# Modulated convolution stack: stores by partition half, a compact operand copy, interleaved PSUM products

## What was changed

Three things are changed. A store takes one half of the partitions, that is two neighbouring samples, with the channel as the outermost dimension, where it took all partitions and two samples that lie two apart; the last quad is stored in four pieces of one sample each. ScalarE copies every fourth position of the input to a dense tile `x3`, and product a2 reads that tile; buffers of `xin` are now released by the copy. The two halves of the products bc2, bc1 and bc3 are written to alternate columns of PSUM instead of one behind the other, and `s_sb`, `e_sb` and the views of the last VectorE step follow that order.

```diff
--- before.py
+++ after.py
@@ -112,6 +112,7 @@
         d_sb = sb("d_sb", [P, 2, 2, ND])
         dd_sb = sb("dd_sb", [P, 2, 2, 2, NI])
         dx_sb = bufs(sb, "dx_sb", 2, [P, 2, 2, NI])
+        x3 = sb("x3", [P, 2, NI])
 
         A_sb = bufs(sb, "A_sb", 2, [P, 2, K, C])
         R_sb = bufs(sb, "R_sb", 2, [P, 2, NR, C])
@@ -121,8 +122,8 @@
         di_sb = sb("di_sb", [P, 2, C])
 
         t_sb = bufs(sb, "t_sb", 2, [P, 2, NQ])
-        s_sb = sb("s_sb", [P, 2, 2, NQ])
-        e_sb = sb("e_sb", [P, 2, 2, 2, NQ])
+        s_sb = sb("s_sb", [P, 2, NQ, 2])
+        e_sb = sb("e_sb", [P, 2, 2, NQ, 2])
         ot = bufs(sb, "ot", NO_T, [P, 2, L])
 
         p_c = bufs(ps, "p_c", 2, [P, 2, 512])
@@ -166,6 +167,7 @@
         d_made = sem("d_made")
         dd_made = sem("dd_made")
         dx_made = sem("dx_made")
+        x3_made = sem("x3_made")
         a2_done = sem("a2_done")
         bc2_done = sem("bc2_done")
         a13_done = sem("a13_done")
@@ -350,19 +352,26 @@
             sp.dma_start(wn[:], weights.rearrange("l o i k -> o l i k")).then_inc(w_loaded, 16)
 
             def load(q, j):
-                wait(sp, a2_done, q - NX + 1)
+                wait(sp, x3_made, q - NX + 1)
                 wait(sp, d_made, q - NX + 1)
                 wait(sp, dx_made, q - NX + 1)
                 b = 4 * q + 2 * j
                 sp.dma_start(xin[q % NX][:, j, PADL:PADL + L], x[b:b + 2].rearrange("a c l -> (a c) l"))\
                     .then_inc(x_loaded[q % NX], 16)
 
-            def store(q, i):
+            def store(q, j):
+                sp.wait_ge(y02_made, 2 * q + 2)
+                sp.wait_ge(y13_made, 2 * q + 2)
+                sp.wait_ge(edge_put, q + 1)
+                b = 4 * q + 2 * j
+                sp.dma_start(out[b:b + 2].rearrange("i c l -> c i l"), ot[q % NO_T][j * C:(j + 1) * C])\
+                    .then_inc(stored[q % NO_T], 16)
+
+            def store_sample(q, i, j):
                 sp.wait_ge(y02_made, 2 * q + i + 1)
                 sp.wait_ge(y13_made, 2 * q + i + 1)
                 sp.wait_ge(edge_put, q + 1)
-                b = 4 * q + i
-                sp.dma_start(out[b:b + 3:2], ot[q % NO_T][:, i]).then_inc(stored[q % NO_T], 16)
+                sp.dma_start(out[4 * q + 2 * j + i], ot[q % NO_T][j * C:(j + 1) * C, i]).then_inc(stored[q % NO_T], 16)
 
             for q in range(2):
                 for j in range(2):
@@ -377,11 +386,15 @@
                     sp.wait_ge(a2_done, q + 1)
                     for j in range(2):
                         load(q + 3, j)
-                for r in (range(LATE + 1) if q == LATE else range(q, q + 1) if q > LATE else ()):
-                    for i in range(2):
-                        store(r, i)
+                for r in (range(LATE + 1) if q == LATE else range(q, q + 1) if LATE < q < QUADS - 1 else ()):
+                    for j in range(2):
+                        store(r, j)
+            for i in range(2):
+                for j in range(2):
+                    store_sample(QUADS - 1, i, j)
             for s in range(NO_T):
-                sp.wait_ge(stored[s], 32 * len(range(s, QUADS, NO_T)))
+                n = len(range(s, QUADS, NO_T))
+                sp.wait_ge(stored[s], 32 * n + (32 if s == (QUADS - 1) % NO_T else 0))
 
         @block.tensor
         def _(pe):
@@ -511,33 +524,37 @@
                                         H_sb[rows, i, NH - 1], start=True, stop=True, skip_group_check=True)
                 ins.then_inc(T_done, 1)
 
-            def part(q, bank, c0, blocks, moving):
+            def part(q, bank, blocks, moving):
 
                 for n, blk in enumerate(blocks):
                     for i in range(2):
                         rows = slice(i * C, (i + 1) * C)
                         for j in range(2):
-                            ins = pe.matmul(bank[j * C:(j + 1) * C, i, c0:c0 + NQ], Tw[q % NW][rows, blk, j, :],
+                            ins = pe.matmul(bank[j * C:(j + 1) * C, i], Tw[q % NW][rows, blk, j, :],
                                             moving(rows, j, n), start=(n == 0), stop=(n == len(blocks) - 1),
                                             skip_group_check=True)
                 return ins
 
+            def parity(bank, h):
+                return bank[:, :, h::2]
+
+            def half(bank, h):
+                return bank[:, :, h * NQ:(h + 1) * NQ]
+
             def product_a2(q):
                 bank = p_c[q % 2]
                 pe.wait_ge(T_sums, 3 * (q + 1))
-                pe.wait_ge(x_loaded[q % NX], 32 * (q // NX + 1))
                 wait(pe, y02_made, 2 * q)
-                a = xin[q % NX]
-                part(q, bank, 0, (B_SS, B_SS + 1, 0),
-                     lambda rows, j, n: a[rows, j, 3 + 4 * n:3 + 4 * n + 4 * NQ - 3:4]).then_inc(a2_done, 1)
+                pe.wait_ge(x3_made, q + 1)
+                part(q, bank[:, :, 0:NQ], (B_SS, B_SS + 1, 0), lambda rows, j, n: x3[rows, j, n:n + NQ]).then_inc(a2_done, 1)
 
             def product_bc2(q):
                 bank = p_c[(q + 1) % 2]
                 pe.wait_ge(dx_made, q + 1)
                 wait(pe, y13_made, 2 * q)
                 a = dx_sb[q % 2]
-                part(q, bank, 0, (B_S, B_S + 2, 0), lambda rows, j, n: a[rows, j, 0, n:n + NQ])
-                part(q, bank, NQ, (B_S + 1, B_S + 3), lambda rows, j, n: a[rows, j, 1, n:n + NQ]).then_inc(bc2_done, 1)
+                part(q, parity(bank, 0), (B_S, B_S + 2, 0), lambda rows, j, n: a[rows, j, 0, n:n + NQ])
+                part(q, parity(bank, 1), (B_S + 1, B_S + 3), lambda rows, j, n: a[rows, j, 1, n:n + NQ]).then_inc(bc2_done, 1)
 
             def product_a13(q):
                 bank = p_c[q % 2]
@@ -547,21 +564,21 @@
                 def odd(of):
                     return lambda rows, j, n: d_sb[rows, j, of, 1 + 2 * n:1 + 2 * n + 2 * NQ - 1:2]
 
-                part(q, bank, 0, (B_U, B_U + 2, 0), odd(0))
-                part(q, bank, NQ, (B_U + 1, B_U + 3), odd(1)).then_inc(a13_done, 1)
+                part(q, half(bank, 0), (B_U, B_U + 2, 0), odd(0))
+                part(q, half(bank, 1), (B_U + 1, B_U + 3), odd(1)).then_inc(a13_done, 1)
 
             def product_bc1(q):
                 bank = p_c[(q + 1) % 2]
                 pe.wait_ge(dd_made, q + 1)
                 pe.wait_ge(s_made, 2 * (q + 1))
-                part(q, bank, 0, (8, 4, 0), lambda rows, j, n: dd_sb[rows, j, 0, 0, n:n + NQ])
-                part(q, bank, NQ, (6, 2), lambda rows, j, n: dd_sb[rows, j, 0, 1, n:n + NQ]).then_inc(bc1_done, 1)
+                part(q, parity(bank, 0), (8, 4, 0), lambda rows, j, n: dd_sb[rows, j, 0, 0, n:n + NQ])
+                part(q, parity(bank, 1), (6, 2), lambda rows, j, n: dd_sb[rows, j, 0, 1, n:n + NQ]).then_inc(bc1_done, 1)
 
             def product_bc3(q):
                 bank = p_c[q % 2]
                 pe.wait_ge(e_made, 4 * (q + 1))
-                part(q, bank, 0, (7, 3), lambda rows, j, n: dd_sb[rows, j, 1, 0, n:n + NQ])
-                part(q, bank, NQ, (5, 1), lambda rows, j, n: dd_sb[rows, j, 1, 1, n:n + NQ]).then_inc(bc3_done, 1)
+                part(q, parity(bank, 0), (7, 3), lambda rows, j, n: dd_sb[rows, j, 1, 0, n:n + NQ])
+                part(q, parity(bank, 1), (5, 1), lambda rows, j, n: dd_sb[rows, j, 1, 1, n:n + NQ]).then_inc(bc3_done, 1)
 
             p_e = p_h[:, 0]
 
@@ -712,6 +729,13 @@
                     act.activation(Tw[q % NW][:, 0:8, j], p_h[:, j, 0:8 * C].rearrange("p (a c) -> p a c", c=C), ACT.Copy,
                                    scale=pcol(W_S0, 2 * q + j)).then_inc(T_evac, 1)
 
+            def make_x3(q):
+
+                act.wait_ge(padded, NX)
+                act.wait_ge(x_loaded[q % NX], 32 * (q // NX + 1))
+                wait(act, a2_done, q)
+                act.activation(x3[:], view(xin[q % NX][:], 3, ((XW, 2), (4, NI))), ACT.Copy).then_inc(x3_made, 1)
+
             def evac_t(q):
                 act.wait_ge(a2_done, q + 1)
                 wait(act, s_made, 2 * (q - 1))
@@ -739,6 +763,7 @@
             act.wait_ge(put["oT"], 1)
             copy(o_st[:], p_y[:, 1, 0:3 * C].rearrange("p (a c) -> p a c", c=C), copied["o_st"], 0.125)
             evac_T(0)
+            make_x3(0)
             evac_H(1)
             act.wait_ge(made["c"], 2)
 
@@ -747,6 +772,7 @@
                 if 0 < q < QUADS - 1:
                     evac_H(q + 1)
                 if q + 1 < QUADS:
+                    make_x3(q + 1)
                     evac_T(q + 1)
                 if q + 2 < QUADS:
                     evac_R(q + 2, p_k)
@@ -876,9 +902,9 @@
                 wait(dve, e_made, 4 * q)
                 for i in range(2):
                     dve.wait_ge(t_made, 2 * q + i + 1)
-                    dve.scalar_tensor_tensor(out=s_sb[:, i], in0=p_c[(q + 1) % 2][:, i].rearrange("p (h n) -> p h n", h=2),
+                    dve.scalar_tensor_tensor(out=s_sb[:, i], in0=p_c[(q + 1) % 2][:, i].rearrange("p (n h) -> p n h", h=2),
```

(14 more changed lines are left out.)

## The program it belongs to

```python
TYPES = ('same', 'upsample', 'same', 'downsample')
def _layer(x, style, w, b, mw, mb, typ):
    s = style @ mw.T + mb
    weight = SCALE * w * s[:, None, :, None]
    demod = lax.rsqrt(jnp.sum(weight * weight, axis=(2, 3)) + EPS)
    weight = weight * demod[:, :, None, None]
    # same: conv, 3 taps; upsample: transposed conv, stride 2, then blur (1,3,3,1)
    # downsample: blur (1,3,3,1), then conv, stride 2
...
out = x
for i, typ in enumerate(TYPES):
    out = _layer(out, style, weights[i], biases[i], mod_w[i], mod_b[i], typ)
x = x + out
```

## Baseline

| what | value |
|---|---|
| time, median of 3 runs | 245.08 us (244.25 to 245.46) |
| profiled execution: its time, its span | 244.21 us, 242.4 us |
| TensorE matmul busy | 160.7 us (66%) |
| VectorE busy | 131.9 us (54%) |
| ScalarE, GpSimd busy | 48.8 us (20%), 74.5 us (31%) |
| read, written in HBM | 8.87 MB, 8.39 MB |
| one input load, 512 KB: issue to landing | 5.3 us |
| mean granted TensorE clock | 0.836 of full speed |

### Its profile

How to read it: one execution, slowest core, us unless ns; L and a number is a source line. 1 busy time by engine, 2 the same in 40 slices (tenths; PEclk the granted TensorE clock), 3 DMA queues, 4 the chain that set the end, 5 groups by cost and what they waited for, 6 DMA issues and landing times.

```text
span 242.4 us, 5841 instructions
## 1 busy us (share of the span) xinstructions
PE 160.7 (66%) x2585; PEld 113.4 (47%) x2585; DVE 131.9 (54%) x185; ACT 48.8 (20%) x110; POOL 74.5 (31%) x101
## 2 busy tenths in 40 slices
PE   8979889999999999999999801996970000000000
PEld 5649555666657768867878601873540000000000
DVE  8996483696499696694793992039982000000000
ACT  2335323041223242333323100320100000000000
POOL 7664330834459540730600088018000000000000
PEclk9758999999999999999999975899996555555555
DMA  6770004014005111111152115111111111111111
GB/s 182 232 189 3 0 3 176 0 21 160 3 0 190 54 55 55 55 55 53 57 173 89 53 55 201 58 55 53 55 53 53 53 53 53 53 53 53 53 53 44
DMA packets 9144, 17.62 MB, mean 73 GB/s; under 512 B 4480, under 2 KB 5024, under 8 KB 9120
## 3 DMA queue, kind: packets, MB, share of 16 engines
q1 hardware_dynamic: 9056, 17.24, 19.8%
q10 hardware_dynamic: 64, 0.02, 0.0%
HBM read 8.87 MB, written 8.39 MB: 71 GB/s over the span
## 4 chain that ended last, share of the span: by engine, by line
PE 42%; DVE 12%; SPq 9%; issue 7%; POOL 2%; DMA 1%; ACT 1%; POOLq 1%; DVEq 0%
PE p_c L520 24%; PE p_h L505 5%; PE p_k L487 5%; SPq L365 5%; SPq L357 4%; DVE ot L902 3%; PE p_k L470 2%; DVE e_sb L890 2%; DMA xin<-in_x_dram 1%; DVE pvec L776 1%; POOL dx_sb L225 1%; DVE cid L780 1%; PE p_h L591 1%; POOLq L46 1%; PE p_h L584 1%
## 5 line engine op out<-in xcount | busy, mean ns | idle before, releaser
L520 PE MATMUL p_c<-dd_sb,Tw 64*64 64x256 f32 x576 | 34.5, 377 | 1.4 <-DVE e_sb L890 1.4
L902 DVE SCALAR_TENSOR_TENSOR ot<-p_c,pvec,e_sb 128x508 f32<-128x508 f32 x32 | 34.4, 1175 | 1.7 <-PE p_c L520 1.5
L890 DVE SCALAR_TENSOR_TENSOR e_sb<-p_c,pvec,s_sb 128x512 f32<-128x512 f32 x32 | 21.8, 743 | 21.9 <-PE p_c L520 21.9
L520 PE MATMUL p_c<-xin,Tw 64*64 64x256 f32 x192 | 23.6, 632 | 15.1 <-POOL Tw L217 13.6
L225 POOL TENSOR_TENSOR dx_sb<-xin 128x1032 f32<-128x1032 f32 x8 | 19.0, 2378 | 34.9 <-issue 32.6
L520 PEld LDWEIGHTS p_c<-dd_sb,Tw 64*64 64x64 f32 x576 | 23.9, 132 | 9.0 <-DVE e_sb L890 2.3
L487 PE MATMUL p_k<-R_sb,F_st 64*64 64x192 f32 (+1 forms) x576 | 22.0, 300 | 0.7 <-ACT Tw L709 0.7
L487 PEld LDWEIGHTS p_k<-R_sb,F_st 64*64 64x64 f32 x576 | 20.3, 135 | 4.0 <-issue 3.9
L879 DVE SCALAR_TENSOR_TENSOR s_sb<-p_c,pvec,t_sb 128x512 f32<-128x512 f32 x16 | 11.3, 745 | 18.9 <-PE p_c L520 18.8
L871 DVE TENSOR_TENSOR dd_sb<-d_sb 128x2064 f32<-128x2064 f32 x8 | 20.4, 2548 | 0.3
L520 PEld LDWEIGHTS p_c<-xin,Tw 64*64 64x64 f32 x192 | 8.2, 152 | 26.0 <-POOL Tw L217 14.6
(11 more groups left out here) (139 smaller groups left out, 171.7 us busy)
## 6 DMA issues: line engine op xcount, KB each, us to landing
xin<-in_x_dram SPq DMA_DIRECT2D x16, 512.0 KB, 5.3
out_dram<-ot SPq DMA_DIRECT2D x16, 512.0 KB
wn<-in_L_cond_weights_dram SPq DMA_DIRECT2D x1, 192.0 KB, 3.4
mwn<-in_L_cond_mod_w_dram SPq DMA_DIRECT2D x1, 128.0 KB, 2.3
xe<-in_x_dram SPq DMA_DIRECT2D x2, 64.0 KB, 10.3
cn<-in_cond_dram ACTq DMA_DIRECT2D x1, 16.0 KB, 2.1
bn<-in_L_cond_mod_b_dram ACTq DMA_DIRECT2D x1, 1.0 KB
bn<-in_L_cond_biases_dram ACTq DMA_DIRECT2D x1, 1.0 KB
```

What stands on the lines that cost most here:

```text
L520: ins = pe.matmul(bank[j * C:(j + 1) * C, i, c0:c0 + NQ], Tw[q % NW][rows, blk, j, :], moving(rows, j, n), start=(n == 0), stop=(n == len( ...
L890: dve.scalar_tensor_tensor(out=e_sb[:, i, w], in0=p_c[q % 2][:, i, w * NQ:(w + 1) * NQ].unsqueeze(1).to_broadcast([P, 2, NQ]), scalar=pcol ...
L902: dve.scalar_tensor_tensor(out=view(o, 4 + par, ((2, 2), (4, n))), in0=bank[:, i].rearrange("p (h n) -> p h n", h=2)[:, :, 1:1 + n], scala ...
```

## A guess before measuring

The prediction took the stores, not computing, to bound the tail. Last quad's product at 158.7 us - 12 (copy) + 11.7 (to last result) - 1 (denser step) + 6 (last stores) + 1.8 (span to time) gave 165 us, range 158 to 179.

## Timing with the edit

Faster: a run takes 32.7% less time than it did.

The changed kernel takes 165.06 us where the kernel before takes 245.01 us: a ratio of 0.6733, 95% interval 0.6708 to 0.6759. A second set of runs of the same kernel gave 164.87 us and 0.6742 (0.6712 to 0.6772); its profile is shown here, since in the first set the profiled execution ran at a mean granted clock of 0.829 of full speed and took 181.51 us, while the other three took 164.65 to 165.23 us.

What follows compares the result with a forecast made beforehand.

Steps and rivals of the forecast that it cites:

- Stores spread over two engines, so that they bound the tail: Tail of the old kernel: each store uses only two DMA engines, so 8.39 MB at 54 GB/s take 155 us.
- At least 150 GB/s with the new stores, and a tail of 6 us: Stores with 64 channels outermost: all engines, at least 150 GB/s, leaving 1 MB, about 6 us, after the last result.
- Neither stores nor loads hold up the computing any more: Unstalled quads of 17.2 us: last quad's product starts at 158.7 us, then 11.7 us to the last result.
- the five stores that block the queue for 50 us: Old kernel's queue: issuing five stores alone blocks it for 50 us, and the loads behind start late.
- The compact copy gives 12 us: First product of each quad: 2.94 us falls to about 1.4, giving 1.5 us in each of eight quads, 12 us.
- The denser last step of VectorE gives about 1 us at the end: Last VectorE step: denser outputs take about 1 us off the end of the kernel.
- the interleaved writes cost nothing: Products' writes to PSUM: no cost expected from interleaving them.
- The way to a slower kernel that was named: Half-partition stores again on few engines at 50 GB/s: 168 us from about 84 end at 252 us; slower 0.02.

## Review

### Why the prediction was right in its sum, and where its terms were off

The main cause is the target of the old stores. It had two samples as its outermost dimension, and the stores ran at 53 to 57 GB/s with a DMA share of 0.13, which is 2 of 16 engines; 8.39 MB at 54 GB/s are 155 us that begin only when the first outputs are ready (first store at 73.67 us, end of the span at 242.4, with loads in the same queue between). With nothing changed but the target of that store, to one dimension of 128 rows (for which the two samples had to be neighbours), the kernel took 176.0 us instead of 244.9. A busy engine moved 26 GB/s with the old target (52 GB/s at a share of 12.6%) and 25 with the new one (401 GB/s at 99.5%), so it is the number of engines at work that changed; that the shape and not the place of the target sets this number is inferred. With the changed kernel's stores alone, from half of the partitions and with the channel outermost, it took 179.1 us. With the copy and the interleaving but the old stores it took 240.5 us, where the kernel before took 244.3 beside it.

The Trainium skill states the rule: by "DMA: Bandwidth & Descriptors", section "Why a DMA increments its semaphore by 16 and not by 1", a transfer gets the largest number of engines, up to 16, that divides the sizes of the slowest dimension on both its sides. By that rule a target of 2 x 64 rows gets 2 engines, one of 64 or 128 rows gets 16. The traces agree: the share was 0.13 with the former (2/16 is 0.125), and 0.99 in a burst of either of the latter two (132.3 to 135 us of the whole change, 171.5 to 173.5 us of the kernel with targets of 128 rows).

Point by point:

- *Stores spread over two engines, so that they bound the tail: right.* The prediction inferred it from the busy share and the dimension of two; the one-line change of the target, with its 68.9 us, bears it out.
- *At least 150 GB/s with the new stores, and a tail of 6 us: right.* A half-partition store with no load beside it moved about 205 GB/s; the tail was 5.4 us.
- *Neither stores nor loads hold up the computing any more, and the last result without the computing's own gains comes at 170.4 us (158.7 + 11.7): right within 1.4 us.* With the new stores alone it came at 171.75 us. In the kernel before, TensorE stood still from 139 to 151 us (0.64 us busy of 12). When only the loads were moved to another queue, this stall went (11.89 us busy), and the time stayed at 245.2 us: the stall had been hidden under the stores. One reading was off: the five stores that block the queue for 50 us from 168.72 us on held up no load, since the last loads were issued at 137.20 us; those that came late stood behind the stores issued at 125.00 us.
- *The compact copy gives 12 us: a little too much.* It brought 10.6 us (179.06 to 168.44). The first product of a quad fell from 2.92 to 1.53 us, 1.4 us a quad instead of the 1.5 that had been reckoned from products with dense operands; eight times that is 11.1. The remaining half microsecond fits the last quad: it has no weight step, and there VectorE, not TensorE, sets the pace, with its last step of the quad before (4.55 us for four instructions) ahead of its next work. This last part is read from the timeline and was not tried alone.
- *The denser last step of VectorE gives about 1 us at the end, and the interleaved writes cost nothing: the cost right, the gain mis-sized.* This is the term that failed: the interleaving brought 3.6 us (168.44 to 164.87; in the profiled executions the last result came 2.60 us earlier). The prediction counted the step only where it is the last work of the kernel. But each quad's first product reuses the PSUM bank that the first two of the step's four instructions read, and it waited for them already in the kernel before, where these two are 2.28 us of the chain and the product starts 0.14 us behind them. With the new stores and the copy a gap of about 0.1 us was left and a quad took 15.69 us; with the interleaving as well the gap was gone and a quad took 15.39 us. Up to the second product of the last quad but one this makes 0.73 us (134.04 against 133.31 us). The other 1.87 us came behind it, where without the interleaving all eight instructions of VectorE's step in the last two quads were on the path, at 1.22 us each against 0.77 with it. The matmuls took 377 ns each with either layout, so the writes to every second column cost nothing that can be seen.

Worked out to the end of the profiled span, the terms were 170.4 - 12 - 1 + 6 = 163.4 us; the runs showed 171.75 - 10.84 - 2.60 + 5.4 = 163.7 us (differences of the last result in the profiled executions). So the time was met to a tenth of a microsecond because the errors of the terms have both signs, not because each term was that good: such closeness is luck. The way to a slower kernel that was named, new stores on few engines again, did not come about. What was seen with half the partitions is half the rate (205 GB/s against 410), which now costs only a part of the tail (5.2 us with the new stores alone against 3.5 us with stores to 128 rows).

### What to carry to other kernels

Read the DMA share together with the rate: a steady low share while a queue is backed up (here 0.13 at 53 GB/s) points to transfers that use few engines, and then the outermost dimension of both sides is the first thing to look at. Remove the bound that ends last before counting any other gain: here 14 us of faster computing were worth 4 us while the old stores stood, and a visible 12 us stall was worth nothing. Look in the chain for the places where it passes from the busiest engine to another one and back, as it did here ahead of each quad's first product: a shorter step there brings something in every round, and not only at the end.

### What the runs showed of the hardware

A store from half of the partitions moved half the rate. The view of the DMA of the whole change, 129 to 141 us in slices of 0.3 us; the burst is two 512 KB stores:

```profile
DMA  0000000000289999999679997540000000000002
GB/s 0 0 0 0 0 0 0 0 0 0 55 205 205 205 218 218 205 205 205 178 259 287 314 259 164 178 137 14 14 27 0 0 0 0 0 0 0 0 0 55
```

The same view of the kernel before with the store of 128 rows, 120 to 136 us in slices of 0.4 us, again with two 512 KB stores:

```profile
DMA  0000001049999990000000001000000000000000
GB/s 0 0 0 0 0 0 41 0 154 399 379 420 410 410 410 31 10 0 0 0 0 0 0 0 41 0 0 0 0 0 0 0 0 0 0 0 0 0 0 0
```

The engines are as busy in both (9 tenths in the full slices), but 64 partitions gave about 205 GB/s and 128 partitions about 410. Later in the first burst the rate rises to 259 to 314 GB/s, which fits the stores of both halves under way together. By the Trainium skill, "SBUF — State Buffer", section "Door 1: The DMA port swizzle", partitions 0 to 63 reach only 8 of 16 ports, and the page measured 196 GB/s for them against 328 for all, on 1 MiB. The trace agrees in the first value (205 GB/s); its second is higher, so that the factor is 2.0, that of the ports, where the page's two measured values give 1.67. The two kernels differ in the order of rows in HBM as well, so the partitions as the sole reason are argued, not isolated. The kernel with the stores of all partitions took 176.0 us where the one with stores of halves and otherwise the same computing took 179.1 us, with a tail of 3.5 us instead of 5.2.

Steps of 16 bytes cost on TensorE and VectorE, steps of 8 bytes hardly. The groups of the kernel with the new stores alone, whose first product reads every fourth position and whose last VectorE step writes every fourth:

```profile
L913 DVE SCALAR_TENSOR_TENSOR ot<-p_c,pvec,e_sb 128x508 f32<-128x508 f32 x32 | 34.9, 1204 | 1.3 <-PE p_c L531 1.0
L531 PE MATMUL p_c<-dd_sb,Tw 64*64 64x256 f32 x576 | 34.6, 377 | 1.1 <-DVE e_sb L901 0.8
...
L531 PE MATMUL p_c<-xin,Tw 64*64 64x256 f32 x192 | 23.5, 631 | 2.1 <-DVE Tw L217 1.0
```

A matmul of the same size took 631 ns with the operand at steps of 16 bytes and 377 ns dense; the product that reads `d_sb` at steps of 8 bytes took 386 ns. An instruction of VectorE's last step took 1204 ns with outputs 16 bytes apart and 767 ns with outputs 8 bytes apart; the same kind of instruction with 512 dense outputs (`e_sb`) took 745 ns. ScalarE's copy out of every fourth position of SBUF took 1182 ns for 516 elements in the whole change, while its evacuation of 512 elements from PSUM took 692 ns. These two differ in their source as well, so what the step alone costs there is not shown; the copy lay beside the path.
